# Attention on 8 cores: all eight column blocks of each numerator tile through the DMA transpose, none through TensorE

**Trace summary.** How to read it: one execution, slowest core, us unless ns; L and a number is a source line. 1 busy time by engine, 2 the same in 40 slices (tenths; PEclk the granted TensorE clock), 3 DMA queues, 4 the chain that set the end, 5 groups by cost and what they waited for, 6 DMA issues and landing times.

```text
span 536.0 us, 13307 instructions; the slowest of 8 cores (531.6 to 536.0 us)
## 1 busy us (share of the span) xinstructions
PE 483.2 (90%) x5258; PEld 272.7 (51%) x5258; DVE 374.6 (70%) x661; ACT 389.6 (73%) x596; POOL 347.3 (65%) x312
## 2 busy tenths in 40 slices
PE   0028979999999999999999999999999999999985
PEld 0023435345555555565555565655655656555552
DVE  1498838567779876767777777787777777777622
ACT  2645524599988977788888889888888887778710
POOL 1274445656689986587677777877777757667631
PEclk9999867888888888999999999999999999999998
DMA  8945000087777665676777797777787789999972
GB/s 188 225 136 163 36 0 1 10 138 125 113 120 119 119 120 104 121 124 126 121 120 119 130 137 120 130 137 121 128 140 137 123 157 201 179 180 212 161 171 102
DMA packets 211133, 68.51 MB, mean 128 GB/s; under 512 B 203648, under 2 KB 203648, under 8 KB 211072
## 3 DMA queue, kind: packets, MB, share of 16 engines
q1 hardware_dynamic: 208912, 67.65, 68.3%
q10 hardware_dynamic: 2160, 0.01, 0.3%
HBM read 13.12 MB, written 4.19 MB: 32 GB/s over the span
## 4 chain that ended last, share of the span: by engine, by line
PE 68%; DVE 14%; DMA 5%; issue 5%; ACT 3%; POOL 3%; SPq 1%; POOLq 0%; ACTq 0%; DVEq 0%
PE FB L466 21%; PE SC L484 21%; PE AV L534 15%; PE TO L511 6%; DVE hmax L920 3%; DMA QK<-in_L_conv_qkv_w_dram 3%; DVE nmax L922 2%; PE TO L544 2%; DMA out_dram<-xres 2%; ACT Pr L683 1%; DVE QK L805 1%; DVE V L854 1%; POOL V L1075 1%; POOL PTD L1061 1%; DVE yf L909 1%
## 5 line engine op out<-in xcount | busy, mean ns | idle before, releaser
L1080 POOL TENSOR_TENSOR PHL<-Pr,PHL 128x768 f16<-128x768 f32 x128 | 210.4, 1645 | 105.4 <-ACT PHL L694 105.3
L683 ACT ACTIVATE Pr<-SC,nbias,sscale 128x1024 f32<-128x1024 f32 (+1 forms) x154 | 160.1, 1057 | 57.3 <-DVE nbias L923 56.3
L917 DVE TENSOR_REDUCE nmax<-SC 128x1 f32<-128x1024 f32 x102 | 124.7, 1223 | 53.6 <-PE SC L484 52.8
L484 PE MATMUL SC<-QK 64*128 64x512 f16 x1024 | 140.2, 394 | 0.6 <-ACT Pr L683 0.6
L694 ACT ACTIVATE PHL<-Pr 128x768 f16<-128x768 f32 x128 | 108.0, 844 | 4.1
L534 PEld LDWEIGHTS AV<-V,PTD 128*128 128x128 f16 x2304 | 89.2, 99 | 32.7 <-issue 8.3
L466 PE MATMUL FB<-XN,Wqkv 128*128 128x512 f16 x360 | 101.1, 412 | 5.0 <-DVE yf L906 3.8
L534 PE MATMUL AV<-V,PTD 128*128 128x65 f16 (+1 forms) x2304 | 92.7, 195 | 1.5 <-DVE on L937 1.5
L929 DVE TENSOR_TENSOR PTE<-TO,PTE 128x256 f16<-128x256 f32 x128 | 53.5, 418 | 20.0 <-ACT PTE L700 19.5
L484 PEld LDWEIGHTS SC<-QK 64*128 64x128 f16 x1024 | 40.9, 96 | 43.5 <-issue 12.3
L511 PE MATMUL TO<-id,Pr 128*128 128x128 f32 x256 | 55.6, 300 | 1.8 <-issue 0.9
(11 more groups left out here) (107 smaller groups left out, 472.1 us busy)
## 6 DMA issues: line engine op xcount, KB each, us to landing
xc<-in_x_dram SPq DMA_DIRECT2D x8, 512.0 KB, 5.1
xres<-in_x_dram SPq DMA_DIRECT2D x16, 256.0 KB, 3.3
out_dram<-xres SPq DMA_DIRECT2D x16, 256.0 KB, 3.7
QK<-in_L_conv_qkv_w_dram SPq DMA_DIRECT2D x6, 512.0 KB, 17.3
PTD<-PHL SPq DMA_TRANSPOSE x128, 3.7
PTD<-in_L_conv_proj_w_dram SPq DMA_DIRECT2D x1, 1024.0 KB, 20.4
V<-in_L_conv_gn_w_dram SPq DMA_DIRECT2D x1, 256.0 KB, 10.8
V<-in_L_conv_gn_b_dram SPq DMA_DIRECT2D x1, 256.0 KB, 11.3
```

Of the source, the lines that this page charges most:

```text
L484: yield nc.tensor.matmul(SC[:, bank, :], QK[rows, slot, 0, pq, t * P:(t + 1) * P], QK[rows, slot, 1, pk, half * HALF:(half + 1) * HALF], s ...
L683: ins = nc.scalar.activation(Pr[:, n % 2, cols], banks, ACT.Exp, bias=nbias[:, n % 4:n % 4 + 1], scale=sscale[:, 0:1])
L917: chain(v.tensor_reduce(nmax[:, q:q + 1], parts[0][1], AX.X, ALU.max, negate=True))
L1080: v.tensor_tensor(PHL[:, n % NPHL, LO], Pr[:, n % 2, 0:DC], PHL[:, n % NPHL, HI], ALU.subtract).then_inc(pl_done, 1)
```

**Starting point.**

| what | value |
|---|---|
| device time of the profiled execution | 537.72 us |
| its span, slowest core (cores 531.6 to 536.0) | 536.0 us |
| PE busy | 483.2 us (90%) |
| DVE / ACT / POOL busy | 374.6 / 389.6 / 347.3 us |
| DMA queue q1 | 67.65 MB, 68.3% of 16 engines' span |
| ACT L694, HI of 768 columns | 128 times, 844 ns each |
| ACT L700, HI of 256 turned columns | 128 times, 371 ns each |
| DVE L929, LO of 256 turned columns | 128 times, 418 ns each |
| POOL L1080, LO of 768 columns | 128 times, 1645 ns each |
| DMA transpose, issue to landing | 128 times, median 3.7 us |

**Reference program.**

```python
xn = ((xg - mean) * jax.lax.rsqrt(var + EPS)).reshape(b, c, t)
xn = xn * gn_w[:, None] + gn_b[:, None]
qkv = jnp.einsum('oc,bct->bot', qkv_w, xn) + qkv_b[:, None]
q, k, v = jnp.split(qkv.reshape(b * N_HEADS, 3 * c // N_HEADS, t), 3, axis=1)
weight = jnp.einsum('bct,bcs->bts', q * scale, k * scale)
weight = jax.nn.softmax(weight.astype(jnp.float32), axis=-1)
a = jnp.einsum('bts,bcs->bct', weight, v)
hh = jnp.einsum('oc,bct->bot', proj_w, a.reshape(b, c, t)) + proj_b[:, None]
return (xf + hh).reshape(b, c, h, w)
```

**Modification.** The TensorE path of columns 768 to 1023 goes: its transposes, the ACT copy and the DVE subtraction from TO, the buffer PTE and three semaphores. ACT makes HI of all 1024 columns at once; POOL makes LO of the first 768 as before, DVE LO of the last 256 from Pr; the DMA transpose waits for both and turns 2 x 1024 columns, not 2 x 768.

```diff
-        PTD = sb("PTD", [P, NPT, 2, ND, P], F16)
-        PTE = sb("PTE", [P, NPT, 2, ST - ND, P], F16)
-        PHL = sb("PHL", [P, NPHL, 2, DC], F16)
+        PTD = sb("PTD", [P, NPT, 2, ST, P], F16)
+        PHL = sb("PHL", [P, NPHL, 2, T], F16)
...
                 sp.wait_ge(pl_done, n + 1)
+                sp.wait_ge(pd_done, n + 1)
                 sp.dma_start_transpose(PTD[:, n % NPT].rearrange("p a s t -> p (a s) t"),
...
-            def transposes(n):
-
-                pe.wait_ge(e_done, n + 1)
-                wait(pe, tl_done, n)
-                wait(pe, at_read, (n - 5) // 4)
-                for c in range(ND, ST):
-                    last = nc.tensor.transpose(TP[:, c - ND, :], Pr[:, n % 2, c * P:(c + 1) * P], id32[:])
-                last.then_inc(t_done, 1)
...
-                nc.scalar.activation(PHL[:, n % NPHL, HI], Pr[:, n % 2, 0:DC], ACT.Copy).then_inc(ph_done, 1)
-
-            def transposed_hi(n):
-
-                act.wait_ge(t_done, n + 1)
-                wait(act, av_tile, n - NPT + 1)
-                nc.scalar.activation(PTE[:, n % NPT, HI], TP, ACT.Copy).then_inc(th_done, 1)
+                nc.scalar.activation(PHL[:, n % NPHL, HI], Pr[:, n % 2], ACT.Copy).then_inc(ph_done, 1)
...
-            def transposed_lo(n):
-
-                dve.wait_ge(th_done, n + 1)
-                v.tensor_tensor(PTE[:, n % NPT, LO], TP, PTE[:, n % NPT, HI], ALU.subtract) \
-                    .then_inc(tl_done, 1)
+            def numerators_lo(n):
+
+                dve.wait_ge(ph_done, n + 1)
+                v.tensor_tensor(PHL[:, n % NPHL, LO, POOL_COLS:T], Pr[:, n % 2, POOL_COLS:T],
+                                PHL[:, n % NPHL, HI, POOL_COLS:T], ALU.subtract).then_inc(pd_done, 1)
```

More of the change, by code:

```diff
@@ L116 @@
 NPHL = 4
-ND = 6
-DC = ND * 128
+POOL_COLS = 768
 VW = 72
@@ L263, in bass_groupnorm_attention_kernel @@
         MEANS = AV[:, HALF - KC:HALF]
-        TP = TO[:, 0:(ST - ND) * P].rearrange("p (c t) -> p c t", t=P)
         OT = TO[:, HALF - TG:HALF]
@@ L306, in bass_groupnorm_attention_kernel @@
         pl_done = sem("pl_done")
-        t_done = sem("t_done")
-        th_done = sem("th_done")
-        tl_done = sem("tl_done")
+        pd_done = sem("pd_done")
         turned = [sem(f"turned{c}") for c in range(NPT)]
@@ L525, in weighted_sum @@
                     wait(pe, on_done, count)
-                pe.wait_ge(tl_done, n + 1)
                 pe.wait_ge(turned[n % NPT], 16 * (n // NPT + 1))
@@ L532, in weighted_sum @@
                         v = VL[:, b, c, h] if pv == LO else VH[:, b, c, h, 0:D + 1]
-                        pt = PTD[:, n % NPT, pp, c, :] if c < ND else PTE[:, n % NPT, pp, c - ND, :]
-                        last = nc.tensor.matmul(SUMS[:, k, 0:cols], pt, v,
+                        last = nc.tensor.matmul(SUMS[:, k, 0:cols], PTD[:, n % NPT, pp, c, :], v,
                                                 start=(c == 0 and pp == pv), stop=(c == ST - 1 and pp == LO))
@@ L541, in outputs_transposed @@
                 wait(pe, at_read, count)
-                wait(pe, tl_done, min(4 * count + 8, IMAGES * STEPS))
                 for j in range(2):
@@ L588, in _ @@
                         outputs_transposed(n // 4 - 2)
-                    if n >= 1:
-                        transposes(n - 1)
                     item, lo, hi = portion(b, i)
@@ L611, in _ @@
             weighted_sum(last - 4)
-            transposes(last - 1)
             weighted_sum(last - 3)
@@ L677, in numerators @@
                 wait(act, pl_done, n - 1)
-                wait(act, t_done, n - 1)
+                wait(act, pd_done, n - 1)
                 if n == 1:
@@ L771, in _ @@
                     if n % 4 == 1 and n >= 9:
-                        act.wait_ge(t_done, n)
                         outputs_read(n // 4 - 2)
-                    if n >= 1:
-                        transposed_hi(n - 1)
                     item = finished(n - 1)
@@ L787, in _ @@
                                 normalised_hi(1, kc)
-            transposed_hi(IMAGES * STEPS - 1)
             for count in (IMAGES * 16 - 2, IMAGES * 16 - 1):
@@ L1001, in _ @@
                         row_max(1, 0)
-                    if n >= 1:
-                        transposed_lo(n - 1)
+                    numerators_lo(n)
                     item = finished(n)
@@ L1009, in _ @@
             normalised_outputs(IMAGES * 16 - 2)
-            transposed_lo(IMAGES * STEPS - 1)
             for item in DRAIN_FILLERS:
@@ L1079, in numerators_lo @@
                 pool.wait_ge(ph_done, n + 1)
-                v.tensor_tensor(PHL[:, n % NPHL, LO], Pr[:, n % 2, 0:DC],
-                                PHL[:, n % NPHL, HI], ALU.subtract).then_inc(pl_done, 1)
+                v.tensor_tensor(PHL[:, n % NPHL, LO, 0:POOL_COLS], Pr[:, n % 2, 0:POOL_COLS],
+                                PHL[:, n % NPHL, HI, 0:POOL_COLS], ALU.subtract).then_inc(pl_done, 1)
             def residual_with_bias(k):
```

**Outcome.** Run time went up by 3.8%.

The kernel got slower: 556.1 us against 536.2 us, ratio 1.0377 (95% interval 1.0339 to 1.0415), about 20 us. The profiled execution took 558.02 us, its span was 556.3 us (cores 547.0 to 556.3), at about the granted clocks of before.

A forecast was written before the change was run, and what follows sets the result against it. The prediction took TensorE as the bound, with the DMA taking over after the change. Gains of 8 us in the slow-clock stage and 8 us in the middle, less 10 us in the last, net 6 us less: 530 us, range 513 to 556.

The forecast's parts named there:

- TensorE bounds the loop: Main loop: TensorE without its transposes runs a step in about 2.8 us; 8 us back in 24 slow-clock steps, 8 in 76.
- DVE and POOL keep their sizes: Loop step: DVE and POOL work stays as long as before, ACT gains slightly, and none fills a 2.8 us step.
- The DMA takes over from TensorE as the bound in the middle: Middle 76 steps: transposes of 2.8 to 3.0 us set the pace; step from 3.1 to about 3.0 us.
- In the last stage the longer transposes show as 10 us: Last stage, queue at 98.6%: a third more transpose work is 18 us, of which 10 us were expected to show.
- The strongest other side: DMA at 3.2 us a transpose: middle gains nothing or loses little, last stage pays 18 us, about 552 us; slower overall 0.38.

**Why the prediction was wrong.**

The main cause of the measured loss (556.1 us against 536.2) is that DVE's subtraction for the last 256 columns lost its PSUM operand. With both inputs in SBUF it waits for POOL's subtraction, or another instruction of POOL, where that came first (it lasted longer than 0.5 us in 63 of 128 steps), and DVE then holds up the row maxima and the bank of the fillers. Changing nothing in the kernel before but that operand's place, from PSUM to SBUF, cost 24.5 us (536.4 to 560.9); replacing the subtraction in the changed kernel by a one-input reduction over the same columns gave 20.5 us back (556.1 to 535.6). The second cause is the bytes of the DMA: turning 12 of the 16 blocks in the changed kernel gave 10 us back, 7.7 of them in the last 29 steps.

- *TensorE bounds the loop, and without its transposes it needs about 0.3 us less a step, which gives back 8 us in the first 24 steps and 8 us in the next 76.* Right as a mechanism, the sizes not. With DVE's subtraction left out of the changed kernel (532.0 us), TensorE was busy for 97.9 of 100 us in the middle, at 2.87 us a step where the kernel before needed 3.07: 0.2 us less. The first 24 steps gained 2.1 us (76.7 to 74.6) and the next 76 gained 15.2 us (243.9 to 228.7), in one profiled execution each. That the two add up to about the forecast 16 us is luck. This kernel also spares DVE an instruction.
- *"DVE and POOL keep their sizes; none of them fills a 2.8 us step".* This is the step that failed. The subtraction kept its 256 columns, but its mean went from 418 to 833 ns, 53 us of DVE time over 128 steps. It was sized by its elements, where the place of its operands decides. Against the changed kernel without that subtraction, the changed kernel lost 13.1 us in the first 64 steps and 13.0 us in the next 34, which is the whole gain and 10 us more. The one-input reduction in its place cost 4.4 us of these 26.
- *The DMA takes over from TensorE as the bound in the middle.* Wrong. The DMA's busy share rose to 1.14 there in the kernel without DVE's subtraction, and TensorE was busy for 97.9 of 100 us all the same. The busy share counts the time that packets take; two transposes in flight together moved 281 to 290 GB/s in the changed kernel, one alone about 213. It was not a measure of what the queue can still take.
- *In the last stage the longer transposes show as 10 us.* Right in mechanism and nearly in size: this stage (29 steps) lost 7.3 us (90.8 to 98.1), and with the DMA's bytes of before it came back to 90.4. Leaving out DVE's subtraction alone gains nothing there (98.9), because the queue that issues the DMAs sets the pace: 3.0 us a transpose and 0.6 us for each load and store, in a step of 3.4 us, and from step 109 on with both subtractions done 0.5 to 4.3 us before their transpose was issued.
- *The strongest other side: DMA time scales with bytes, the middle gains nothing, the last stage pays 18 us, 552 us in all.* Its time was near, its reason holds for half of the loss: with the bytes of before the changed kernel still took 546.0 us, and the last stage paid 7 us. A number that fits is no evidence for its mechanism.

The sum by stages, after against before: 3.7 + 6.1 + 7.3 = 17.1 us; the loop also began 2.3 us later in that execution (105.0 against 102.7) and ended about 1 us later behind the last step, which makes the 20.3 us between the two spans.

The traces show how the two engines meet. POOL's subtraction takes 1.64 us alone. DVE's, which takes 0.41 to 0.43 us alone, took 1.76 us in one step of the changed kernel and 1.33 us in one of the kernel before with its operand moved to SBUF, and both times it ended 0.28 us after POOL's. All 128 one-input reductions took 407 to 422 ns, and all 128 subtractions with one operand in PSUM 412 to 426 ns. The Trainium skill states the rule, in "SBUF — State Buffer", section "Who interferes with whom": a DVE instruction with two SBUF inputs contends with a GpSimd instruction that reads SBUF, the order of issue decides who blocks, and a reduction never contends on trn2. The traces agree, with these numbers. When POOL came second, within 0.1 us (34 steps), its record took 1.88 us, which is 0.24 us more than alone.

The same could be seen in the trace of before. DVE's minimum over two single-element maxima in SBUF (nmax from hmax) had a mean of 880 ns for one element. The durations, min/median/max in ns, the longest ones beside POOL:

```profile
L922 DVE TENSOR_TENSOR nmax<-hmax x26: 159/941/1401, 105.3 to 505.6; 128x1 f32<-128x1 f32 x26
```

What stays open: how much of TensorE's gain a kernel would keep that gives all 1024 columns of LO to POOL, or splits them so that DVE reads PSUM. Neither was tried. Nor does any run say why DVE's subtraction was long in 63 of 128 steps of the changed kernel and in 100 of 128 in the kernel before with its operand moved.

**What to carry to other kernels.**

When work is moved between engines, write down for each instruction where both inputs lie, before and after; a two-input DVE instruction that loses its PSUM operand is to be priced, where POOL came first, at what is left of the POOL instruction beside it and 0.28 us (here up to 2.06 us for 0.42), and where DVE came first at its own time. Who comes first varies from step to step, so take the price from a trace: the mean here was 0.83 us, and 1.07 us in the kernel before with the operand moved. Split a change by stages: here the same kernel was bound by DVE in its first 98 steps and by the DMA queue in its last 29, and one number for the whole hid both.

**What the runs showed of the hardware that wasn't expected.**

- The wait shows as a longer instruction on both sides: DVE's subtraction took up to 2064 ns, and when DVE came first (at 330.61, for 0.43 us), POOL's took 1.89 us instead of 1.64. POOL can lose less, as DVE's instruction is short: its mean rose from 1645 to 1734 ns.
- The busy share of the DMA engines went to 1.14 over 100 us at 184 GB/s with TensorE busy for 97.9 of them, while a share of 1.15 at 200 GB/s, with loads and stores among the transposes, held it up.
- Issuing a DMA transpose occupies SyncE's queue: a median of 1.43 us for 12 blocks and 2.07 us for 16, and 3.0 us late in the loop.
